# Windowed attention in a three-stage kernel: mask added by TensorE, maximum subtracted by VectorE, one exponential per unit, and sums of the probabilities as a column of the values

**Profiler page.** One profiled execution on the slowest core, in us unless ns is written; L12 is line 12 of the kernel. 1 busy time (PEld: TensorE's weight loads), 2 busy tenths in 40 slices (PEclk: granted clock), 3 DMA queues, 4 the chain that ended last, 5 costly groups with the idle time before them and its releaser, 6 DMA issues. The chain is left out here.

```text
span 2753.5 us, 62005 instructions
## 1 busy us (share of the span) xinstructions
PE 2446.4 (89%) x21988; PEld 2236.8 (81%) x21988; DVE 2127.2 (77%) x5308; ACT 1375.2 (50%) x2649; POOL 1498.5 (54%) x1401
## 2 busy tenths in 40 slices
PE   3999999999999999999999999858777776389997
PEld 3899989998999899988999899847666665389897
DVE  5777787778777877788778877657888887556878
ACT  2555555555555555555555455346545444155542
POOL 7555565556555655565556655553232266272545
PEclk7999999999999999999999999979998888699999
DMA  5210011101110101011100002021001022496854
GB/s 127 68 43 33 12 53 46 46 20 53 46 46 19 53 35 38 28 25 63 46 31 20 22 15 73 16 79 59 25 25 41 25 70 95 163 314 199 250 175 159
DMA packets 130625, 189.59 MB, mean 69 GB/s; under 512 B 13424, under 2 KB 105072, under 8 KB 130416
## 3 DMA queue, kind: packets, MB, share of 16 engines
q1 hardware_dynamic: 116592, 149.00, 16.2%
q0 software_dynamic: 13824, 37.77, 4.6%
HBM read 86.05 MB, written 74.97 MB: 58 GB/s over the span
## 5 line engine op out<-in xcount | busy, mean ns | idle before, releaser
L318 POOL TENSOR_TENSOR hid_lo<-hid,hid_hi 128x512 fp32r<-128x512 f32 x384 | 511.7, 1345 | 51.5 <-ACT hid_hi L413 50.7
L408 ACT ACTIVATE hid<-ps_hid,b 128x512 f32<-128x512 f32 x384 | 264.6, 689 | 424.7 <-PE ps_hid L36 345.1
L34 PE MATMUL ps_hid<-w_hi,hid_lo 128*128 128x256 f32 x1536 | 449.0, 292 | 3.6 <-POOL hid_lo L318 3.6
L35 PE MATMUL ps_hid<-w_lo,hid_hi 128*128 128x256 f32 x1536 | 436.3, 284 | 0.0
L36 PE MATMUL ps_hid<-w_hi,hid_hi 128*128 128x256 f32 x1536 | 435.7, 284 | 0.0
L340 POOL TENSOR_TENSOR rs<-ve,minus_half 128x1 f32<-128x1 f32 x192 | 130.8, 681 | 510.9 <-DVE ve L611 510.4
L34 PE MATMUL ps_hid<-h1T_hi,w_lo 128*128 128x512 f32 x768 | 307.1, 400 | 10.4 <-ACT hid L408 8.4
L34 PEld LDWEIGHTS ps_hid<-w_hi,hid_lo 128*128 128x128 f32 x1536 | 295.8, 193 | 15.2 <-issue 11.2
L35 PE MATMUL ps_hid<-h1T_lo,w_hi 128*128 128x512 f32 x768 | 302.7, 394 | 0.0
L36 PE MATMUL ps_hid<-h1T_hi,w_hi 128*128 128x512 f32 x768 | 301.5, 393 | 0.0
L35 PEld LDWEIGHTS ps_hid<-w_lo,hid_hi 128*128 128x128 f32 x1536 | 296.1, 193 | 0.0
(11 more groups left out here) (280 smaller groups left out, 7198.6 us busy)
## 6 DMA issues: line engine op xcount, KB each, us to landing
hraw<-state SPq DMA_DIRECT2D x48, 512.0 KB, 3.0
sorted_x<-zeros SPq DMA_DIRECT2D x20, 1024.0 KB, 5.5
f_xb<-sorted_x SPq DMA_DIRECT2D x80, 256.0 KB, 4.0
sorted_z<-f_zb SPq DMA_DIRECT2D x80, 256.0 KB, 3.0
w_raw<-in_w SPq DMA_DIRECT2D x12, 1024.0 KB, 9.9
w_raw<-in_moe SPq DMA_DIRECT2D x48, 128.0 KB, 2.3
y_dram<-a_y SPq DMA_DIRECT2D x8, 512.0 KB, 2.9
w_raw<-y_dram SPq DMA_DIRECT2D x8, 512.0 KB, 5.6
```

The source lines that it names most:

```text
L34: pe.matmul(out, a[1], b[0], start=first, stop=False)
L35: pe.matmul(out, a[0], b[1], start=False, stop=False)
L318: pool.tensor_tensor(hid_lo[:, f, :], hid[f % 2][:, :], hid_hi[:, f, :].bitcast(F32), ALU.subtract).then_inc(hid_lo_ready, 1)
L408: act.activation(hid[f % 2][:, :], ps_hid[f % 2][:, :], ACT.Relu, bias=b1[:, f:f + 1]).then_inc(hid_ready, 1)
```

**Starting point.**

- runs, us: 2751.93, 2752.86, 2754.24
- profiled execution, us: 2755.41
- its span, us: 2753.5
- TensorE busy: 2446.4 us (89%)
- VectorE busy: 2127.2 us (77%)
- ScalarE busy: 1375.2 us (50%)
- GpSimd busy: 1498.5 us (54%)
- attention stage: about 1,835 to 2,370 us of the span

**Reference program.**

```python
def _L0_attn_ref(x, Wq, bq, Wk, bk, Wv, bv, Wo, bo):        # x: 8 sequences x 512 tokens x 256
    ...
    q = (x @ Wq + bq).reshape(B, S, nh, hd)                  # 16 heads of 16
    k = (x @ Wk + bk).reshape(B, S, nh, hd)
    v = (x @ Wv + bv).reshape(B, S, nh, hd)
    scores = jnp.einsum('bqhd,bkhd->bhqk', q, k) / jnp.sqrt(jnp.asarray(hd, x.dtype))
    idx = jnp.arange(S)
    band = jnp.abs(idx[:, None] - idx[None, :]) <= half_w    # half_w = 32
    scores = jnp.where(band[None, None, :, :], scores, -jnp.inf)
    attn = jax.nn.softmax(scores, axis=-1)
    out = jnp.einsum('bhqk,bkhd->bqhd', attn, v).reshape(B, S, Hs)
    return out @ Wo + bo
...
h = _L0_tok_ref(x, ...)                                      # 6 encoder layers
h = h + _L0_attn_ref(_layernorm(h, axis=-1), ...)
h = h + _L0_ffn_ref(_layernorm(h, axis=-1), ...)             # 16 experts, top 4, and a shared one
return h
```

**Change tried.** The mask goes into the score banks as two TensorE products of an identity with the mask, and the score products add to them. VectorE takes the maximum from the banks and then subtracts it from the banks into SBUF, and ScalarE takes one exponential over all 8 heads (before: VectorE adds the mask, and ScalarE takes 8 exponentials with the maximum as bias). The mix has the probabilities as its stationary and the values, with a column of ones for each head, as its moving operand, so queries are on the partitions and the reciprocal is of 8 numbers for each query; the product with the ones matrix falls away, and the mixed values are turned by two transposes for each tile. The output bias and the value bias times the output weights are summed once and added by a product in the output projection. Copying the values and normalising x go from VectorE to ScalarE, the low part of the turned output goes from GpSimd to VectorE, and GpSimd's addition of the output bias falls away. The output projection and all that follows it in a sequence come one slot later.

```diff
--- before.py
+++ after.py
@@ -901,7 +901,7 @@
...
 HALF_C = HC // 2
-PAIR = 2 * HD
+HS = HD + 1
...
-FIRST_SLOT, ROUTE_SLOT, SCATTER_SLOT = -5, 8 * SEQS + 13, 8 * SEQS + 17
+FIRST_SLOT, ROUTE_SLOT, SCATTER_SLOT = -5, 8 * SEQS + 14, 8 * SEQS + 18
...
-        vw = sb("vw", [P, NWIN, HEADS, PAIR])
-        ones_of = sb("ones_of", [P, 2, PAIR])
+        vw = sb("vw", [P, NWIN, HEADS, HS])
         s = [sb(f"s{i}", [P, HC, P]) for i in range(2)]
         pT = sb("pT", [P, HC, P])
-        inv = sb("inv", [P, P])
-        oT_f = [sb(f"oT_f{i}", [P, P]) for i in range(2)]
+        inv = sb("inv", [P, HC])
+        o = [sb(f"o{i}", [P, KD, P]) for i in range(2)]
...
-        ps_o, ps_sum = ps_x[:, 0:P], ps_x[:, P:2 * P]
+        ps_o = ps_x[:, 0:HC * HS].rearrange("p (h d) -> p h d", d=HS)
+        ps_oT = ps_x[:, T // 2:T].rearrange("p (k t) -> p k t", k=KD)
...
-            def oT_low(w, n):
-                pool.wait_ge(oT_hi, 8 * w + n + 1)
-                pool.tensor_tensor(oT[1][:, n % 2, :], oT_f[n % 2][:, :], oT[0][:, n % 2, :].bitcast(F32),
-                                   ALU.subtract).then_inc(oT_lo, 1)
...
-            pool.memset(ones_of[:, 1, HD:PAIR], 1.0).then_inc(ones_ready, 1)
             pool.wait_ge(consts_in, 16 * 8)
             pool.tensor_tensor(hmask2[:, :], hmask[:, 0:HALF_C], hmask[:, HALF_C:HC], ALU.add).then_inc(hmask2_ready, 1)
             pool.wait_ge(hmask2_ready, 1)
...
                 for n in range(3 * (slot - SCATTER_SLOT), 3 * (slot - SCATTER_SLOT) + 3):
...
-                    if r == 0:
-                        add_bo(w)
-                    if r in (6, 8, 10, 12):
-                        rstd_y(w, (r - 6) // 2)
+                    if r in (7, 9, 11, 13):
+                        rstd_y(w, (r - 7) // 2)
                     if w > 0 and r + 9 in range(TT):
...
+            def x_norm(w, i):
+                act_e.wait_ge(nb_ready, w)
+                wait(act_e, xT_ps, 2 * w)
+                act_e.activation(xn[:, i, :], x[w % 3][:, i, :], ACT.Identity, bias=nb[:, i:i + 1],
+                                 scale=rs[:, i:i + 1]).then_inc(x_ready, 1)
+            def values(w, m):
+                wait(act_e, o_ps, 8 * (w - 1) + 2 * m + 2)
+                act_e.wait_ge(v_ps, 4 * w + m + 1)
+                act_e.activation(vw[:, 2 * m:2 * m + 2, :, 0:HD], ps_v[m % 2].rearrange("p w (h d) -> p w h d", d=HD),
+                                 ACT.Copy).then_inc(v_ready, 1)
             def exp(w, n):
-                act_e.wait_ge(negmax_ready, 8 * w + n + 1)
-                for h in range(HC):
-                    m = act_e.activation(s[n % 2][:, h, :], s[n % 2][:, h, :], ACT.Exp, bias=negmax[:, n % 2, h:h + 1])
-                m.then_inc(probs, 1)
+                act_e.wait_ge(less_max, 8 * w + n + 1)
+                act_e.activation(s[n % 2][:, :, :], s[n % 2][:, :, :], ACT.Exp).then_inc(probs, 1)
...
-            def oT_high(w, n):
-                act_e.wait_ge(oT_ready, 8 * w + n + 1)
-                wait(act_e, wo_ps, 4 * w + n // 2)
-                act_e.activation(oT[0][:, n % 2, :], oT_f[n % 2][:, :], ACT.Copy).then_inc(oT_hi, 1)
+            def oT_high(w, i):
+                act_e.wait_ge(oT_ps, 4 * w + i + 1)
+                wait(act_e, wo_ps, 4 * w + i)
+                act_e.activation(oT[0][:, :, :], ps_oT, ACT.Copy).then_inc(oT_hi, 1)
...
-            def x_norm(w, i):
-                dve.wait_ge(rs_ready, 4 * w - 4 + i + 1)
-                wait(dve, xT_ps, 2 * w)
-                dve.tensor_scalar(xn[:, i, :], x[w % 3][:, i, :], mv[:, i, 0:1], rs[:, i:i + 1], ALU.subtract,
-                                  ALU.mult).then_inc(x_ready, 1)
+            def x_shift(w):
+                dve.wait_ge(rs_ready, 4 * w)
+                dve.wait_ge(x_ready, 4 * w)
+                dve.scalar_tensor_tensor(out=nb[:, :], in0=mv[:, :, 0], scalar=-1.0, in1=rs[:, :], op0=ALU.mult,
+                                         op1=ALU.mult).then_inc(nb_ready, 1)
...
-            def values(w, m):
-                wait(dve, oT_ps, 8 * (w - 1) + 2 * m + 2)
-                if w == 0 and m == 0:
-                    dve.wait_ge(zeros_ready, 1)
-                    dve.wait_ge(consts_in, 16 * 8)
-                dve.wait_ge(v_ps, 4 * w + m + 1)
-                for odd in range(2):
-                    dve.tensor_tensor(
-                        vw[:, 2 * m:2 * m + 2, odd::2, HD * odd:HD * odd + HD],
-                        ps_v[m % 2].rearrange("p w (h d) -> p w h d", d=HD)[:, :, odd::2, :],
-                        bv[:, :].rearrange("p (h d) -> p h d", d=HD)[:, odd::2, :].unsqueeze(1).broadcast_to(
-                            [P, 2, HEADS // 2, HD]), ALU.add).then_inc(v_ready, 1)
-            def mask_scores(w, n):
-                i = n // 2
+            def neg_max(w, n):
                 dve.wait_ge(scores, 8 * w + n + 1)
+                wait(dve, less_max, 8 * w + n - 1)
+                dve.tensor_reduce(negmax[:, n % 2, :], ps_s[:, :, :], AX_X, ALU.max, negate=True).then_inc(negmax_ready, 1)
+            def subtract_max(w, n):
+                dve.wait_ge(negmax_ready, 8 * w + n + 1)
                 wait(dve, pT_ps, 8 * w + n - 1)
-                kind = 0 if i == 0 else 2 if i == TT - 1 else 1
-                dve.tensor_tensor(s[n % 2][:, :, :], ps_s[:, :, :],
-                                  band[:, kind, :].unsqueeze(1).broadcast_to([P, HC, P]), ALU.add).then_inc(masked, 1)
-            def neg_max(w, n):
-                dve.wait_ge(masked, 8 * w + n + 1)
-                dve.tensor_reduce(negmax[:, n % 2, :], s[n % 2][:, :, :], AX_X, ALU.max,
-                                  negate=True).then_inc(negmax_ready, 1)
+                dve.tensor_tensor(s[n % 2][:, :, :], ps_s[:, :, :], negmax[:, n % 2, :].unsqueeze(2).broadcast_to([P, HC, P]),
+                                  ALU.add).then_inc(less_max, 1)
             def divide(w, n):
-                dve.wait_ge(oT_ps, 8 * w + n + 1)
-                wait(dve, oT_lo, 8 * w + n - 1)
-                dve.reciprocal(inv[:, :], ps_sum).then_inc(inv_ready, 1)
+                i, c = n // 2, n % 2
+                dve.wait_ge(o_ps, 8 * w + n + 1)
+                wait(dve, o_ready, 8 * w + n)
+                dve.reciprocal(inv[:, :], ps_o[:, :, HD]).then_inc(inv_ready, 1)
                 dve.wait_ge(inv_ready, 8 * w + n + 1)
-                dve.tensor_tensor(oT_f[n % 2][:, :], ps_o, inv[:, :], ALU.mult).then_inc(oT_ready, 1)
+                wait(dve, oT_ps, 4 * w + i - 1)
+                dve.tensor_tensor(o[i % 2][:, c, :].rearrange("p (h d) -> p h d", d=HD), ps_o[:, :, 0:HD],
+                                  inv[:, :].unsqueeze(2).broadcast_to([P, HC, HD]), ALU.mult).then_inc(o_ready, 1)
+            def oT_low(w, i):
+                dve.wait_ge(oT_hi, 4 * w + i + 1)
+                dve.tensor_tensor(oT[1][:, :, :], ps_oT, oT[0][:, :, :].bitcast(F32), ALU.subtract).then_inc(oT_lo, 1)
...
                 if unit(slot):
-                    mask_scores(*unit(slot))
                     neg_max(*unit(slot))
+                    subtract_max(*unit(slot))
                 for w, r in active(slot):
+                    if r in (6, 8, 10, 12):
+                        oT_low(w, (r - 6) // 2)
...
+                for w, r in active(slot):
+                    if w > 0 and r == -5:
+                        x_shift(w)
                     if r == -4:
                         xT_low(w, 0)
                         xT_low(w, 1)
-                    if r in (-2, -1, 1, 3):
-                        values(w, (-2, -1, 1, 3).index(r))
-                    if r in (6, 8, 10, 12):
-                        residual(w, (r - 6) // 2)
-                        y_stats(w, (r - 6) // 2)
                     if r in (7, 9, 11, 13):
-                        y_norm(w, (r - 7) // 2)
+                        residual(w, (r - 7) // 2)
...
-                wait(pe, masked, 8 * w + n)
+                wait(pe, less_max, 8 * w + n)
+                if w == 0 and n == 0:
+                    pe.wait_ge(band_ready, 2)
+                kind = 0 if i == 0 else 2 if i == TT - 1 else 1
+                for r in range(2):
+                    pe.matmul(ps_s[:, HALF_C * r:HALF_C * r + HALF_C, :], ident_r[:, :],
+                              band_r[:, kind, :].unsqueeze(1).broadcast_to([P, HALF_C, P]), start=True, stop=False,
+                              skip_group_check=True)
                 for h in range(HALF_C):
                     for b in range(2):
                         first_key = window(2 * i + b)
@@ -1633,7 +1669,8 @@
                             rows = slice(P // 2 * r, P // 2 * r + P // 2)
                             m = pe.matmul(ps_s[QB * b:QB * b + QB, HALF_C * r + h, :],
                                           qm[n % 2][rows, h, QB * b:QB * b + QB],
-                                          kf[w % 2][rows, c, first_key:first_key + WIN], start=True, stop=True)
```

(179 more changed lines are left out.)

15 lines of the change are left out of this document (3 added, 12 removed).

**Outcome.** Slower: a run takes 1.6% more time than it did.

The kernel after takes 2802.71 us (median of 4 runs, 2802.04 to 2806.0), the kernel before 2753.55 us on the same chip: a ratio of 1.0163, with a 95% interval of 1.0145 to 1.0182. It is slower by 1.6%, 49 us by the medians and 45 us by the ratio, and 105 us above the 2698 us that were forecast, outside the range.

A forecast was written before the change was run, and what follows sets the result against it. VectorE was taken to bound the attention stage at 8.33 us a unit. Of 1.16 us less work, 0.95 us was counted over 64 units, 61 us; 2752.9 - 61 + 6 = 2698 us, range 2664 to 2738 us.

The forecast's parts named there:

- VectorE sets the pace, and gets 1.16 us less work for a unit: Attention stage: VectorE limits; shorter reciprocal (0.8 us) and value copies gone (0.36 us) save 1.16 us of 8.33 a unit.
- TensorE's work stays about the same, near 6.3 us a unit: Attention stage, TensorE: losing the ones product (0.72 us) and gaining new products (0.7 us) leaves about 6.3 us a unit.
- the product with the ones: Mix on TensorE: dropping this product was to save 0.72 us a unit, from 25.8 us over 36 units.
- The second term: TensorE's added two masks, bias row and transpose per unit, estimated at 0.7 us, with overlap allowed for.
- It waits in every second slot for the low part: TensorE waits every second slot for the turned output's low part; with other waits, gain falls from 1.16 to 0.95 us.
- The other wait that it named, of the next scores for two VectorE passes: Before the next scores TensorE waits for two VectorE passes instead of one; part of cutting 1.16 to 0.95 us.
- The slower rival in the prediction: Scores, both VectorE passes, low part and mix chain in each slot: 8.6 us a unit, 2775 us; slower had chance 0.07.
- the added slot and the bias sums: One more slot at the end and summing the biases at the start were to cost about 6 us.

**Why the prediction was wrong.**

**The main cause.** The kernel took 2802.71 us, 1.0163 of the kernel before. The change turns the output of each tile by two transposes into the PSUM bank that the mixed values use, and VectorE is the last to read it (the low part of the split output), in order behind its two passes over the scores. The next mix on TensorE waits for that read. With all TensorE work kept and the bank freed by another engine (ScalarE copies it at once, GpSimd makes the low part from the copy), the kernel took 2759.03 us, 0.9996 of the kernel before: this edit is worth 46 us, all of the loss of 45 us by the ratio. It also takes the low part off VectorE, which would be 13 us of the 46 even if all of it lay on the path. One slot of the changed kernel shows it:

```profile
1931.92 0.44 PE L1714 MATMUL a_ps_x<-ident,a_o 128*128 128x128 f32 x2 [0.35 <-DVE a_o L1407]
...
1932.83 1.06 PE L1680 MATMUL a_ps_p<-ident,a_s 128*128 128x128 f32 x8 [0.47 <-ACT a_pT L1279]
1933.50 0.40 ACT L1284 ACTIVATE r_w_lo<-a_ps_x 128x256 fp32r<-128x256 f32 x1
1934.00 1.23 DVE L1396 TENSOR_TENSOR a_s<-a_ps_s,a_negmax 128x1024 f32<-128x1024 f32 x1 [1.00 <-PE a_ps_p L1680]
1935.14 0.41 DVE L1412 TENSOR_TENSOR r_w_lo<-a_ps_x,r_w_lo 128x256 fp32r<-128x256 f32 x1
...
1935.70 1.11 PE L1705 MATMUL a_ps_x<-a_vw,a_pT 128*64 128x17 f32 x32 [1.81 <-DVE r_w_lo L1412]
```

The transposes of the probabilities (L1680) end at 1933.89. They free the tile that VectorE's subtraction (L1396) writes, so it starts at 1934.00, and only behind it, at 1935.14, comes the low part (L1412), although ScalarE's high part was done at 1933.90. The mix starts at 1935.70, and TensorE has stood for 1.81 us. The same slot with the bank freed by ScalarE:

```profile
1931.35 1.07 PE L1684 MATMUL a_ps_p<-ident,a_s 128*128 128x128 f32 x8 [0.47 <-ACT a_pT L1288]
...
1932.28 0.41 ACT L1295 ACTIVATE a_oT_f<-a_ps_x 128x256 f32<-128x256 f32 x1
1932.52 1.23 DVE L1407 TENSOR_TENSOR a_s<-a_ps_s,a_negmax 128x1024 f32<-128x1024 f32 x1 [1.00 <-PE a_ps_p L1684]
...
1932.84 1.11 PE L1709 MATMUL a_ps_x<-a_vw,a_pT 128*64 128x17 f32 x32 [0.42 <-ACT a_oT_f L1295]
```

Here the mix (L1709) starts at 1932.84, beside VectorE's subtraction, after 0.42 us. The wait counted over 400 us of the stage went from 27.2 us to 2.1 us.

**How the work and the waits add up.** The stretch from the first to the last score product, of the kernel before, the changed kernel, and the changed kernel with the bank freed (first TensorE busy, last three numbers granted clock, DMA share, GB/s):

```profile
1825.30:2313.10 487.80, 370.69 (x7349) 324.03 (x7348) 410.21 (x924) 261.89 (x698) 197.23 (x238) 0.89 0.14 48
```

```profile
1820.90:2352.70 531.80, 445.89 (x5627) 375.67 (x5630) 332.81 (x866) 204.31 (x293) 150.91 (x169) 0.85 0.13 43
```

```profile
1821.30:2309.50 488.20, 418.36 (x5631) 353.04 (x5630) 328.21 (x837) 212.11 (x322) 169.31 (x196) 0.90 0.14 45
```

The last row's bounds are the starts of these score products:

```profile
L1674 PE MATMUL a_ps_s<-a_kf,a_qm x1024: 268/269/473, 1821.3 to 2252.0; 64*64 64x128 f32 x171
L1674 PE MATMUL a_ps_s<-w_raw,a_qm x1024: 268/269/473, 1870.4 to 2309.5; 64*64 64x128 f32 x171
```

Over 63 steps a unit is 5.88 us of work and 1.86 us idle before (7.74), 7.08 and 1.36 after (8.44), and 6.64 and 1.11 with the bank freed (7.75). So the change put 1.20 us more of busy time on TensorE (0.76 us at the clock that it has with the bank freed) and could place only 0.50 us of it in idle time, because the mix now stands behind VectorE. With the bank freed the same products fit into the time of the kernel before.

The 43.6 us between the last two rows come in two parts. TensorE was idle 16.1 us less (85.91 to 69.84 us). The wait for the low part fell by far more over this stretch, from 35.3 to 2.6 us (the wait of the mix for ScalarE's copy in its place), but other waits grew, that of the next scores for VectorE from 6.9 to 17.1 us. TensorE's waits over these stretches, of the changed kernel and with the bank freed:

```profile
PE a_ps_x L1705 <- DVE r_w_lo L1412: 35.3, 21, 3.5
...
PE a_ps_s L1662 <- DVE a_s L1396: 6.9, 4, 2.7
```

```profile
PE a_ps_s L1666 <- DVE a_s L1407: 17.1, 13, 8.3
...
PE a_ps_x L1709 <- ACT a_oT_f L1295: 2.6, 6, 0.4
```

And TensorE was busy 27.5 us less with the same products, since each took less time: a mask product 480 ns and not 532 on average from 1850 to 2250 us, at a granted clock of 0.90 and not 0.86. So more than half of what the handoff cost shows as slower products and not as waiting. No run held the clock still to price it alone.

**"VectorE sets the pace, and gets 1.16 us less work for a unit": right as to the work, wrong as to the time.** By the rows above VectorE's busy time fell from 410.21 to 332.81 us, by the unit from 6.51 to 5.28 us, 1.23 us less. The reciprocal over 8 columns and not 128 took 206 ns and not 955. But the pace went over to TensorE and to its handoffs, so the freed time became waiting: from 1850 to 2250 us VectorE waited 39.5 us for the scores and 19.9 us for the mix, where the kernel before had 1.6 us on the mix.

**"TensorE's work stays about the same, near 6.3 us a unit": wrong.** This is one of the two steps that failed, by the size of two terms. TensorE was busy 5.88 us a unit before and 7.08 after (6.64 at the clock that it had with the bank freed). The prediction took the product with the ones, 0.72 us a unit, as a clean saving. The saving was nil: the mix took 1.24 us a unit before and 1.29 after. Both rows of the mix before (25.8 and 26.1 us) count time in which the two overlap, and the mix of the values was itself rebuilt. At the full clock the 64 products of the kernel before, which use 32 columns of the array each, took 1.10 us in a row (from 2075.77 to 0.66 us behind 2076.21), and the 32 of the kernel after, which use 64 columns each, took 1.11 us in the slot above:

```profile
2075.77 0.65 PE L1659 MATMUL a_ps_x<-a_pT,a_vw 128*32 128x64 f32 x32 [2.46 <-DVE a_oT_f L1387]
...
2076.21 0.66 PE L1659 MATMUL a_ps_x<-a_pT,a_ones_of 128*32 128x64 f32 x32
```

The Trainium skill, in "TensorE: Matmul & The Clock Gate", Part 3, says that small products in different tiles of the array run at the same time; the trace agrees with that, as in either kernel each part of the array gets 16 products. But both kernels also load 2048 stationary columns in all for a mix, which could set the time as well, and no run here tells the two apart. The second term is what was added: 1.30 us a unit (mask 0.9, transposes 0.2, bias row 0.16), where 0.7 was estimated.

**"It waits in every second slot for the low part": the right mechanism, much too small.** This is the other step that failed. The prediction named this wait, and took 0.2 us a unit off the gain for all waits. The kernel with the bank freed puts this one at 46 us, 0.7 us a unit. From 1850 to 2250 us the waits for the low part and for the division before the output is turned took 27.2 and 20.2 us; in the slot above the first alone is 1.81 us. The other wait that it named, of the next scores for two VectorE passes, did not grow: 12.1 us of 400 before, 2.1 after. What was missed is that VectorE does not come to the low part when the input is ready, but behind a subtraction that itself waits for transposes that TensorE has just made: TensorE waits for an engine that waits for TensorE. The slower rival in the prediction, one chain from the scores through both passes and the low part to the mix, came nearest; the chain in the slot above starts at the transposes of the probabilities and has only the second pass in it. The rival put 0.3 us on a unit (8.6 against 8.33, which was read from one stretch) and came to 2775 us; measured over the stage it was 0.7 us (8.44 against 7.74). All of slower had been given a chance of 0.07.

**The mask part was not at fault.** Mask products, subtraction and one exponential put alone into the kernel before gave 2750.55 us, ratio 0.9969. Leaving only the mask products out of the changed kernel gave back about 15 us, where their busy time is 58 us (0.9 us for each of 64 units). The mix part alone, with the old mask and the eight exponentials, took 2867.7 us, ratio 1.0395: there a mask pass and a maximum stand ahead of the low part, both behind the transposes.

**Why there is no gain once the wait is gone.** With the bank freed the kernel only equals the one before (0.9996), where 55 us less had been forecast. TensorE is then busy 6.64 us a unit, 0.76 us more than before; 64 times that is 49 us, about what is missing. That this work is the cause was not shown: with the mask products left out too, the kernel took only 8 us less (by the two intervals 8 us give or take 5), while the granted clock fell from 0.90 to 0.84 and the wait of the output's turn for the division grew from 21.3 to 31.8 us. That wait comes from the shared bank too: the turn of a tile waits for one division more than the tile's two (`8 * w + 2 * i + 3` in the diff), because the values of the next unit already lie in the bank. No run gave the turned output a bank of its own, so how the rest divides between work, clock and the remaining handoffs stays open. The last score to the end took 7 us more, about the 6 us that was put down for the added slot and the bias sums.

**What to carry to other kernels.**

Before work is moved off the busiest engine, list for each shared bank who must read it last, and what stands ahead of that read in that engine's own order: in the slot shown, a 0.41 us read behind a 1.23 us pass left TensorE idle for 1.81 us. Free a shared bank with the engine that comes to it first, and do the arithmetic from the copy. And when the busiest engine is unloaded by 1.2 us of 7.7, the next one, here TensorE at 77%, needs its own sum: take groups of small products that overlap as one stretch (1.10 us here, not 0.65 and 0.66), and do not book a saving for half of them before the rest is priced in its new form.

**What the runs showed of the hardware.**

The wait of the mix guards a bank whose columns it does not share: the mixed values lie in columns 0 to 135, the turned output in 256 to 511. The Trainium skill, in "PSUM — Partial Sum Buffer", section "PSUM bank collisions raise a hardware error", says that two engines on one bank and the same partitions collide even at different addresses, so a wait is set by the bank and the partitions. Both tensors here lie on all 128 partitions. No run here tried it without the wait.

Much of the work taken from TensorE did not come back as time. Stretches 1850 to 2250 us, of the changed kernel and of the same without the mask products:

```profile
1850.00:2250.00 400.00, 338.13 (x4245) 285.07 (x4235) 254.72 (x677) 152.53 (x220) 81.51 (x101) 0.86 0.09 31
```

```profile
1850.00:2250.00 400.00, 321.17 (x4226) 286.22 (x4225) 260.41 (x692) 156.17 (x227) 85.83 (x105) 0.83 0.09 32
```

The clock fell from 0.86 to 0.83. From the first to the last score product the kernel without the mask products took 520.0 us:

```profile
1820.50:2340.50 520.00, 415.52 (x5504) 370.56 (x5504) 334.81 (x867) 203.86 (x293) 150.87 (x169) 0.83 0.13 43
```

By the unit that is 6.60 us busy and 1.66 us idle, against 7.08 and 1.36 with them. So 0.9 us of mask products a unit were left out, TensorE was busy only 0.48 us less and idle 0.30 us more, and a unit got shorter by 0.19 us. A score product takes 269 ns in the median and 473 ns at most, as the rows of the score products above show, which I read as the two levels of 2.4 and 1.2 GHz; part of what is taken away comes back as slower products. The kernel with the mask part alone had the highest clock in the stretch from 1850 to 2250 us, 0.93, and was with 0.9969 one of the two fastest.
